# One bias matmul of 320 columns in place of five of 64 in the last layer of a graph network

## The diff under test

The bias row `b23` is held five times side by side, loaded by ten small transfers at the start where there were two. One matmul of 320 columns with `start=True` writes the bias of all five tiles into the bank; each tile's product is then added with `start=False`. The order of the other work and all waits are as before. The new order of sums is bias first, product second.

```diff
-        b23 = sb("b23", [1, 64])
+        b23 = sb("b23", [1, T * 64])
...
-            c(b23[:, 0:32], a["L3_gnn_b2f"])
-            c(b23[:, 32:64], a["L3_gnn_b2b"])
+            for t in range(T):
+                c(b23[:, 64 * t:64 * t + 32], a["L3_gnn_b2f"])
+                c(b23[:, 64 * t + 32:64 * t + 64], a["L3_gnn_b2b"])
...
                 pe.wait_ge(msg3_ready, past(turn.g))
+                pe.matmul(lin_ps, ones[:, :], b23[:, :], start=True, stop=False)
                 for t in range(T):
-                    pe.matmul(lin_ps[:, t * 64:(t + 1) * 64], hidden3[:, t * P:(t + 1) * P], w23[:, :], start=True, stop=False)
-                    last = pe.matmul(lin_ps[:, t * 64:(t + 1) * 64], ones[:, :], b23[:, :], start=False, stop=True)
+                    last = pe.matmul(lin_ps[:, t * 64:(t + 1) * 64], hidden3[:, t * P:(t + 1) * P], w23[:, :],
+                                     start=False, stop=(t == T - 1))
                 last.then_inc(lin_mm, 1)
```

## The computation

```python
fwd_in = concatenate([x_future, x_past, edge_attr], axis=1)
flow_fwd = relu(relu(fwd_in @ W1f + b1f) @ W2f + b2f)     # 80 -> 64 -> 32
fwd_agg = segment_sum(flow_fwd, future, num_segments=n)
bwd_in = concatenate([x_past, x_future, edge_attr], axis=1)
flow_bwd = relu(relu(bwd_in @ W1b + b1b) @ W2b + b2b)
bwd_agg = segment_sum(flow_bwd, past, num_segments=n)
```

## Where the time went without the edit

| what | value |
|---|---|
| median of 3 runs | 23528.46 us |
| span of the profiled execution | 23517.4 us |
| PE (TensorE) busy | 18948.4 us, 81% |
| POOL (GpSimd) busy | 17252.1 us, 73% |
| DVE (VectorE) busy | 10926.2 us, 46% |
| ACT (ScalarE) busy | 5453.3 us, 23% |
| mean granted clock of TensorE | 0.622 of full |

### Profiler output for the unedited kernel

How to read it: one execution, slowest core, us unless ns; L and a number is a source line. 1 busy time by engine, 2 the same in 40 slices (tenths; PEclk the granted TensorE clock), 3 DMA queues, 4 the chain that set the end, 5 groups by cost and what they waited for, 6 DMA issues and landing times.

```text
span 23517.4 us, 340303 instructions
## 1 busy us (share of the span) xinstructions
PE 18948.4 (81%) x77445; PEld 14832.6 (63%) x77445; DVE 10926.2 (46%) x34184; ACT 5453.3 (23%) x15200; POOL 17252.1 (73%) x16256
## 2 busy tenths in 40 slices
PE   8999999977777776666666688888888888888887
PEld 5666666667777775555555566666666666666666
DVE  8999999933333335666666222222222222222221
ACT  4555555510000001222222211111111111111111
POOL 5666666657777775777777388888888888888884
PEclk9999999955555555655655555555555555555556
DMA  2111111111111111222222133333333333333332
GB/s 44 24 24 24 24 24 24 23 16 17 17 17 17 17 17 30 40 41 40 40 40 40 36 46 46 46 46 46 46 46 46 47 46 46 46 46 46 46 46 40
DMA packets 2100190, 832.43 MB, mean 35 GB/s; under 512 B 1635498, under 2 KB 1928554, under 8 KB 2099356
## 3 DMA queue, kind: packets, MB, share of 16 engines
q0 software_dynamic: 850000, 260.20, 14.0%
q1 hardware_dynamic: 1250156, 571.86, 10.1%
HBM read 757.71 MB, written 72.70 MB: 35 GB/s over the span
## 4 chain that ended last, share of the span: by engine, by line
POOL 37%; issue 23%; DVE 16%; DMA 13%; PE 6%; DVEq 4%; POOLq 1%; ACT 1%; SPq 0%; ACTq 0%
POOL xs L546 22%; POOL back L560 14%; DMA back<-comb,back_idx 8%; DVE msg L1264 5%; DMA xs<-rows,idx 4%; DVE msg L1262 3%; PE ps L761 3%; DVE arena L1254 3%; DVEq L1294 2%; DVE arena L1252 1%; DVEq L1287 1%; DVE arena L1250 1%; DVEq L1520 1%; PE ps L927 1%; DVE vtmp L1237 1%
## 5 line engine op out<-in xcount | busy, mean ns | idle before, releaser
L546 POOL DMA_INDIRECT xs<-rows,idx x9375 | 9129.9, 974 | 3500.0 <-issue 2650.7
L560 POOL DMA_INDIRECT back<-comb,back_idx x3125 | 4948.6, 1584 | 961.1 <-issue 961.1
L546 POOL DMA_INDIRECT xs<-in_x,idx x3125 | 2960.1, 947 | 1484.3 <-issue 1052.6
L1628 DVE TENSOR_TENSOR arena<-arena,idx 128x640 f32<-128x640 int32 x625 | 515.9, 825 | 6550.2 <-PE ps L904 6550.2
L722 PE MATMUL ps<-onehot,arena 128*128 128x64 f32 (+1 forms) x12500 | 2747.2, 417 | 618.7 <-DVE arena L1384 618.7
L722 PEld LDWEIGHTS ps<-onehot,arena 128*128 128x128 f32 (+1 forms) x12500 | 2630.1, 324 | 770.0 <-DVE arena L1384 770.0
L638 PE MATMUL ps<-w,arena 65*128 65x256 f32 x6250 | 2896.2, 649 | 0.0
L638 PEld LDWEIGHTS ps<-w,arena 65*128 65x128 f32 x6250 | 1993.5, 331 | 990.7 <-DVE arena L1254 534.8
L884 PE MATMUL ps<-b,ones 1*128 1x64 f32 x6250 | 2134.6, 443 | 0.0
L883 PE MATMUL ps<-w,arena 128*128 128x64 f32 x6250 | 2044.2, 431 | 0.6 <-ACT arena L1139 0.6
L761 PE MATMUL ps<-ident,xs 128*64 128x128 f32 x6250 | 1401.9, 405 | 679.7 <-DMA xs<-rows,idx 678.4
(11 more groups left out here) (159 smaller groups left out, 24881.4 us busy)
## 6 DMA issues: line engine op xcount, KB each, us to landing
dst_row<-in_dst_tp SPq DMA_DIRECT2D x1250, 160.0 KB
arena<-in_src_tp SPq DMA_DIRECT2D x625, 320.0 KB
xs<-rows,idx POOLq DMA_INDIRECT x9375
arena<-in_featT SPq DMA_DIRECT2D x1250, 40.0 KB
xs<-in_x,idx POOLq DMA_INDIRECT x3125
back<-comb,back_idx POOLq DMA_INDIRECT x3125, 3.1
idx<-in_src SPq DMA_DIRECT2D x2500, 2.5 KB
arena<-in_attrT SPq DMA_DIRECT2D x625, 40.0 KB
```

Source lines behind the costliest of these rows:

```text
L546: pool.indirect_dma_start(xs[:, slot, t * w:(t + 1) * w], None, rows[layer][:, :], bass.IndirectOffsetOnAxis(ap=idx[:, slot, t:t + 1], axi ...
L560: pool.indirect_dma_start(back[t][:, :], bass.IndirectOffsetOnAxis(ap=back_idx[:, slot, t:t + 1], axis=0), comb[:, slot, t * 32:(t + 1) * ...
```

## Measured

Run time went up by 1.2%.

The changed kernel takes 23820.25 us (median of 4 runs, 23798.22 to 23822.06) against 23532.51 us for the kernel before beside it: a ratio of 1.0122 (95% interval 1.0107 to 1.0136), 288 us slower. The profiled execution has a span of 23818.0 us, 300.6 us more than before.

What follows compares the result with a forecast made beforehand. GpSimd, full in the last layer, was taken to bound the kernel, so TensorE's 1.16 ms stayed off the path. The last group, some 2 us shorter, and extra loads, about 3 us, summed to nil: 23,530 us, range 23,495 to 23,570.

Steps and rivals of the forecast that it cites:

- GpSimd is full in the last layer: Last layer's groups: gathers, scatters and the short gaps ahead of them take 8002.3 us of 8,000 us on GpSimd.
- TensorE's saving: Last layer's groups: net about 1.85 us less TensorE work per group, 1.16 ms over 625 groups, not expected off the time.
- 1.85 us less per group: TensorE, per group: five 64-column bias matmuls removed save 3.1 us; one of 320 columns costs about 1.24 us.
- wait for the gathers that much longer: TensorE, once a group: its wait for GpSimd's next gather should grow from 2.1 to about 3.9 us.
- no room in which it waits for another engine: GpSimd, last layer: 8002.3 us of work and fixed 0.3 us gaps in 8,000 us leave no wait for other engines.
- strongest way to slower: Earlier vector work and transfers lengthen 3125 GpSimd scatters by 0.036 us each: about 23,640 us; slower by over 0.2%, chance 0.06.

## Looking back

### Why the prediction was wrong

The prediction was no change, 23,530 us; the kernel took 23820.25. The cause in one sentence: by finishing each group earlier, TensorE released a VectorE comparison (line 1628, 128x640 elements in 0.83 us, by which equal sources within a group are found) onto the start of the group's second gather, and GpSimd, which sets the pace of this stage with five gathers and five scatters a group, was held there for 0.42 us in the mean, in each of 625 groups: 263 of the 288 us.

- That GpSimd is full in the last layer and sets the pace was right. In 8000 us of the changed kernel its gathers, scatters and the 0.30 us gaps ahead of them add up to 8002 us, as before. It also followed that TensorE's saving could not come off the time, and it did not: with the collision removed (the comparison made in five pieces) the kernel with the single bias matmul took 23541.92 us, a ratio of 1.0006 (0.9997 to 1.0016) to the kernel before.
- That TensorE would do 1.85 us less per group (five bias matmuls of 64 columns gone, one of 320 put in) and wait for the gathers that much longer was nearly right. From its first transpose of a group to the comparison's start it became 2.22 us shorter, and its wait for the gathers went from 2.1 to 4.7 us a group. What that sum left out is the product matmuls: five of them back to back took 2.4 us together, where between bias matmuls each had advanced TensorE by about 0.62 us.
- The step that failed: the prediction took the lengths of GpSimd's instructions as fixed while everything around them moved. That there is "no room in which it waits for another engine" was read from the idle time before its instructions, but a hold inside an instruction is counted as busy. The second gather rose from 0.981 to 1.402 us and the third from 0.945 to 1.045 us, other gathers and scatters gave 0.06 us back, and the sum, 0.46 us for each of 625 groups, is the 288 us by which the kernel became slower.
- The prediction did name, with a chance of 0.06 for any slowing of over 0.2%, vector work that shifts in GpSimd's cycle as its strongest way to slower, but priced it on the scatters with 0.036 us each, the spread seen there, for a total of 23,640 us. The gathers were where it struck, and the size of one hit stood in the trace of before: some fifth gathers there, begun behind the comparison, took up to 1.55 us for 0.94.
- That the cause is where the comparison falls, and neither the new matmul nor the loads, was shown four ways. With the comparison in five pieces, SyncE's loads and TensorE's matmuls unchanged, 278 of 293 us went away. With one useless matmul more the kernel fell from 23820 to 23576 us, with two it rose to 23610 us. And the kernel before, with one of its bias matmuls left out, rose from 23527 to 23630 us. The direction was as reckoned each time; in size, only the run with one matmul more fell into the range given ahead, and the other three came out below theirs.

The rule that the five traces with the whole comparison share: a gather that begins between 0.05 and 0.68 us after the start of the 128x640 comparison is lengthened, in every one of 1747 cases, and (but for one) ends 1.64 to 1.69 us after that start. One that begins before the comparison is not touched, and neither were the 86 that began within 0.04 us behind its start. The comparison's own length stays at 0.82 to 0.83 us, except where the two start within 0.05 us of each other: there it was up to 0.90 us. Which resource is held, no run here shows. The Trainium skill, page "SBUF — State Buffer", section "SBUF: two separate sides", says that VectorE and GpSimd share one pair of ports into SBUF under an exclusive lock, which a vector operation with two SBUF inputs takes against a GpSimd operation that reads SBUF. The trace agrees in that direction: the comparison reads two tensors in SBUF, the gather its indices, and the gather begun 0.10 us later took 1.53 us. It does not show the lock held for a whole gather: a comparison begun 0.02 us after a gather's start took 0.84 us, and none took over 0.90 us, though a gather takes 0.94.

Left open are two things that no run set apart. The third gather's 0.10 us goes with the five multiply-and-sum instructions that follow the comparison in VectorE's program: 565 third gathers of the changed kernel are lengthened and end 3.04 us after the comparison's start (quartiles 3.036 and 3.040), so that, less their own 0.94 us, they are let go at 2.10 us, shortly before the last of the five ends at 2.22. And why gathered rows reach TensorE 1.1 us sooner after the last gather, which is a third of the comparison's move from 4.34 to 1.10 us, is not shown. Over all six traces they arrive 1.5 us (median) after the fifth gather's end where that lies over 4.6 us behind the comparison's start, and 2.5 to 3.1 us after it where it lies 1.4 to 3.4 us behind. SyncE issues five loads 0.5 to 3.4 us behind the comparison's start, so they may be what delays the rows, but no run moved them alone.

### What to carry to other kernels

When one engine is full, saving work on another can still move the time, because it moves what the follower releases; ask which instructions of a third engine start on that release, and what the full engine is beginning at that moment. Read the full engine's instructions by their place in the cycle and with their spread, not by their mean: a length of 0.94 us in one group and 1.5 us in the next is a wait that the idle columns don't show. If two instructions must not meet, cut the long one into pieces (0.83 us in one against five of 0.29 us at 1.10 us together was enough here), instead of relying on where they happen to fall.

### What the runs showed of the hardware that was not expected

- An indirect gather on GpSimd was held at its start alone. Begun 0.05 to 0.70 us behind the start of a 128x640 VectorE comparison of two SBUF tensors it waited until 0.70 us after that start. A comparison begun inside it cost nothing: in the kernel before that happened to 598 gathers, and none was over 0.02 us longer than usual.
- Five comparisons of 128x128 back to back let a gather in between: the mean of the second gather was 1.018 us, against 1.402 us beside one comparison of the same size in all.
- More TensorE work made the kernel faster and less made it slower, by 244 and 103 us, with TensorE off the path in both.
